# Projecting queries and keys in chunks of 128 columns, with a new order of all engines

**Trace summary.** How to read it: one execution, slowest core, us unless ns; L and a number is a source line. 1 busy time by engine, 2 the same in 40 slices (tenths; PEclk the granted TensorE clock), 3 DMA queues, 4 the chain that set the end, 5 groups by cost and what they waited for, 6 DMA issues and landing times.

```text
span 194.4 us, 3044 instructions; the slowest of 8 cores (191.2 to 194.4 us)
## 1 busy us (share of the span) xinstructions
PE 168.3 (87%) x986; PEld 118.7 (61%) x986; DVE 160.8 (83%) x337; ACT 118.3 (61%) x342; POOL 51.2 (26%) x65
## 2 busy tenths in 40 slices
PE   1896999989899999998999999999989981295992
PEld 1452694555544599978997868678556441163661
DVE  1379969999999989978959699575999998979981
ACT  2145714704616586995797986885779946246561
POOL 1204000423203376222226222004426046206100
PEclk9999579999999999999999999999999998569699
DMA  5998899720010128980011110000000000000002
GB/s 111 220 316 272 303 311 296 273 62 0 5 54 0 54 54 231 268 311 7 2 19 40 55 47 10 0 0 0 2 5 0 0 0 0 0 0 0 3 0 108
DMA packets 7635, 16.72 MB, mean 86 GB/s; under 512 B 818, under 2 KB 1203, under 8 KB 7620
## 3 DMA queue, kind: packets, MB, share of 16 engines
q1 hardware_dynamic: 7620, 16.53, 27.9%
HBM read 16.00 MB, written 0.52 MB: 85 GB/s over the span
## 4 chain that ended last, share of the span: by engine, by line
PE 43%; DVE 31%; DMA 9%; issue 7%; ACT 5%; SPq 2%; POOL 1%; DVEq 0%; ACTq 0%; POOLq 0%
DMA u_raw<-in_W 9%; PE bank L724 7%; PE bank L779 5%; PE bank L670 5%; PE bank L949 4%; PE bank L580 4%; PE bank L676 3%; DVE wprod L521 3%; PE bank L742 2%; PE bank L919 2%; PE bank L765 2%; PE bank L564 2%; DVE u_q L343 2%; DVE f_q L1064 2%; ACT u_x L325 2%
## 5 line engine op out<-in xcount | busy, mean ns | idle before, releaser
L317 POOL TENSOR_TENSOR u_diag<-ident,u_largest 128x512 bf16<-128x512 bf16 x28 | 33.0, 1184 | 84.9 <-PE bank L358 59.7
L325 ACT ACTIVATE u_x<-u_raw,u_inv 128x128 f32<-128x128 bf16 x112 | 34.9, 395 | 3.0 <-DVE u_inv L308 2.6
L724 PE MATMUL bank<-a_nT,wqkv 128*96 128x128 f32 x256 | 30.1, 273 | 0.5 <-ACT a_nT L798 0.5
L724 PEld LDWEIGHTS bank<-a_nT,wqkv 128*96 128x96 f32 x256 | 28.6, 163 | 1.2 <-ACT a_nT L798 0.6
L779 PE MATMUL bank<-wo,a_o 128*128 128x512 f32 x48 | 22.3, 593 | 0.0
L367 ACT CAST w<-bank 128x512 fp32r<-128x512 f32 x28 | 16.3, 581 | 8.3 <-PE bank L358 8.2
L293 DVE TENSOR_REDUCE u_abs<-u_raw 128x8 bf16<-128x1024 bf16 x14 | 17.0, 1211 | 3.7 <-DMA u_raw<-in_W 3.7
L343 DVE TENSOR_TENSOR u_q<-u_x,u_power 128x1024 bf16<-128x1024 f32 x14 | 18.7, 1341 | 0.1
L358 PE MATMUL bank<-u_diag,u_q 128*128 128x128 bf16 x112 | 11.3, 226 | 3.6 <-ACT w L367 1.8
L335 DVE TENSOR_SCALAR u_power<-u_x 128x1024 uint16<-128x1024 uint16 x14 | 10.6, 756 | 4.4 <-ACT u_x L325 4.4
L358 PEld LDWEIGHTS bank<-u_diag,u_q 128*128 128x128 bf16 x112 | 8.5, 101 | 8.3 <-issue 5.9
(11 more groups left out here) (147 smaller groups left out, 343.5 us busy)
## 6 DMA issues: line engine op xcount, KB each, us to landing
u_raw<-in_W SPq DMA_DIRECT2D x14, 256.0 KB, 3.5
wqkv<-in_Wqkv SPq DMA_DIRECT2D x1, 3072.0 KB, 22.2
wo<-in_Wo SPq DMA_DIRECT2D x1, 3072.0 KB, 15.3
wqkv<-in_Wqkv SPq DMA_DIRECT2D x1, 1536.0 KB, 13.4
low_b<-in_B SPq DMA_DIRECT2D x1, 1024.0 KB, 15.4
low_a<-in_A SPq DMA_DIRECT2D x1, 1024.0 KB, 16.3
a_ctx<-in_ctxT SPq DMA_DIRECT2D x1, 768.0 KB, 9.0
xs<-in_x SPq DMA_DIRECT2D x2, 256.0 KB, 4.0
```

The source lines that it names most:

```text
L317: pool.tensor_tensor(u_diag[:, u % 2, part, :], ident16[:, :].unsqueeze(1).broadcast_to([P, KD, P]), spread(u_largest[:, u, part]), ALU.mu ...
L325: last = act.activation(u_x[:, u % XRING, c, :], u_raw[:, u % RING, c, :], ACT.Copy, scale=u_inv[:, u, c:c + 1])
L724: last = pe.matmul(bank[n % 2][0:HD, h * P:(h + 1) * P], wqkv[:, c, at:at + HD], a_nT[:, c, :], start=(c == 0), stop=(c == KD - 1))
```

**Old kernel.**

- time, median of 3 runs: 198.3 us (196.02 to 198.79)
- the profiled execution: time, span of its slowest core: 196.23 us, 194.4 us
- spans of the 8 cores: 191.2 to 194.4 us
- TensorE (PE) busy: 168.3 us (87%), 986 matmul records
- TensorE weight load (PEld) busy: 118.7 us (61%)
- VectorE (DVE) busy: 160.8 us (83%), 337 instructions
- ScalarE (ACT) busy: 118.3 us (61%), 342 instructions
- GpSimd (POOL) busy: 51.2 us (26%), 65 instructions
- chain that ended last: PE 43%, DVE 31%, DMA 9%, issue 7%, ACT 5%

**Computes.**

```python
H, KV, HD = (16, 4, 96)
G = H // KV
hidden = jnp.concatenate([context, latents], axis=1)
q = (latents @ Wq.T).reshape(b, q_len, H, HD)
k = (hidden @ Wk.T).reshape(b, s_len, KV, HD)
v = (hidden @ Wv.T).reshape(b, s_len, KV, HD)
scores = jnp.einsum('bkgqd,bksd->bkgqs', q, k) * scale   # q: (b, KV, G, q_len, HD)
attn = jax.nn.softmax(scores.astype(jnp.float32), axis=-1)
out = jnp.einsum('bkgqs,bksd->bkgqd', attn, v)
return out @ Wo.T
```

**Change tried.** The four heads of a group, 4x96 columns, are projected as three chunks of 128 columns: a chunk holds one whole head (96 columns) and a third (32 columns) of the fourth head. The columns of the query and key weights are put in that order on the host, as those of the output projection were already. The keys of the four groups are taken the same way. ScalarE then gathers the result with one copy of the three whole heads and three copies of thirds of 32 partitions. The lists of all engines and of the loads are put in a new order.

```diff
             def keys(pe, to, tokens):
-                for g in range(KV):
-                    at = Q + g * HD
+                for m in range(GROUP - 1):
+                    at = Q + m * P
                     for c in range(KD):
-                        last = pe.matmul(to[0:HD, g * P:(g + 1) * P], wqkv[:, c, at:at + HD], tokens(c),
+                        last = pe.matmul(to[:, m * P:(m + 1) * P], wqkv[:, c, at:at + P], tokens(c),
                                          start=(c == 0), stop=(c == KD - 1))
...
-            def queries(pe, t, g, heads):
+            def queries(pe, t, g, m):
...
-                for h in heads:
-                    at = (g * GROUP + h) * HD
-                    for c in range(KD):
-                        last = pe.matmul(bank[n % 2][0:HD, h * P:(h + 1) * P], wqkv[:, c, at:at + HD], a_nT[:, c, :],
-                                         start=(c == 0), stop=(c == KD - 1))
-                if heads[-1] == GROUP - 1:
+                at = (g * (GROUP - 1) + m) * P
+                for c in range(KD):
+                    last = pe.matmul(bank[n % 2][:, m * P:(m + 1) * P], wqkv[:, c, at:at + P], a_nT[:, c, :],
+                                     start=(c == 0), stop=(c == KD - 1))
+                if m == GROUP - 2:
                     last.then_inc(attn_q, 1)
...
         class attn_act:
+            def keys(act, source, to):
+                source = by_head(source[:, 0:(GROUP - 1) * P])
+                act.copy(to[:, 0:GROUP - 1, :, :], source[0:HD, :, :, :])
+                for m in range(GROUP - 1):
+                    last = act.copy(to[m * THIRD:(m + 1) * THIRD, GROUP - 1, :, :], source[HD:P, m, :, :])
+                return last
+
             def keys_context(act, t):
                 act.wait_ge(attn_kc, t + 1)
-                act.copy(a_k[:, t, :, 1:3, :], bank[6][0:HD, :].rearrange("p (g b s) -> p g b s", b=2, s=SEQ))\
-                   .then_inc(attn_kc_sb, 1)
+                attn_act.keys(act, bank[6], a_k[:, t, :, 1:3, :]).then_inc(attn_kc_sb, 1)
...
             def queries(act, t, g):
...
-                act.copy(a_q[:, n % 2, :, :, :].rearrange("p b h q -> p h b q"), by_head(bank[n % 2][0:HD, :]))\
-                   .then_inc(attn_q_sb, 1)
+                source = by_head(bank[n % 2][:, 0:(GROUP - 1) * P])
+                to = a_q[:, n % 2, :, :, :].rearrange("p b h q -> p h b q")
+                act.copy(to[:, 0:GROUP - 1, :, :], source[0:HD, :, :, :])
+                for m in range(GROUP - 1):
+                    last = act.copy(to[m * THIRD:(m + 1) * THIRD, GROUP - 1, :, :], source[HD:P, m, :, :])
+                last.then_inc(attn_q_sb, 1)
...
         @block.sync
...
             load.tokens(sp, 0)
+            load.raw(sp, 0)
+            load.table(sp, "of_context", "of_context", context_table_loaded)
             load.router_keys(sp)
-            load.table(sp, "of_context", "of_context", context_table_loaded)
             load.rows_of_context(sp, 0)
             load.tokens(sp, 1)
             load.table(sp, "of_tokens", "of_tokens", tokens_table_loaded)
-            load.raw(sp, 0)
-            load.unit_matrix(sp)
...
         @block.vector
...
             ffn_dve.hidden(dve, 0, 0)
             ffn_dve.hidden(dve, 0, 1)
+            ffn_dve.rounded(dve, 0, 0)
+            prep.rounded(dve, 12)
             ffn_dve.hidden(dve, 0, 2)
+            ffn_dve.rounded(dve, 0, 1)
             ffn_dve.hidden(dve, 0, 3)
-            ffn_dve.rounded(dve, 0, 0)
-            ffn_dve.rounded(dve, 0, 1)
...
             ffn_dve.hidden(dve, 1, 0)
             ffn_dve.hidden(dve, 1, 1)
+            ffn_dve.rounded(dve, 1, 0)
             ffn_dve.hidden(dve, 1, 2)
+            ffn_dve.rounded(dve, 1, 1)
             ffn_dve.hidden(dve, 1, 3)
-            ffn_dve.rounded(dve, 1, 0)
-            ffn_dve.rounded(dve, 1, 1)
```

More of the change, by code:

```diff
@@ L801, in keys_rows @@
                 act.wait_ge(attn_kx, t + 1)
-                act.copy(a_k[:, t, :, 0:4:3, :], bank[5][0:HD, :].rearrange("p (g b s) -> p g b s", b=2, s=SEQ))\
-                   .then_inc(attn_kx_sb, 1)
+                attn_act.keys(act, bank[5], a_k[:, t, :, 0:4:3, :]).then_inc(attn_kx_sb, 1)
             def values_rows(act, t):
@@ L1186, in _ @@
             load.raw(sp, 7)
+            load.biases(sp)
+            load.w_o(sp)
             load.raw(sp, 8)
-            load.w_o(sp)
             load.raw(sp, 9)
@@ L1192, in _ @@
             load.raw(sp, 12)
-            load.biases(sp)
             load.raw(sp, 13)
@@ L1278, in _ @@
             moe_pe.turn_x(pe, 1)
+            moe_pe.turn_z(pe, 0)
+            moe_pe.score(pe, 1)
+            moe_pe.times_a(pe, 1, (0, 1))
             prep.turn(pe, 0, 1)
-            moe_pe.turn_z(pe, 0)
-            moe_pe.times_a(pe, 1, (0, 1))
-            moe_pe.score(pe, 1)
             moe_pe.times_a(pe, 1, (2, 3))
+            prep.turn(pe, 1, 0)
             moe_pe.times_b(pe, 0)
             moe_pe.turn_z(pe, 1)
-            prep.turn(pe, 1, 0)
+            prep.turn(pe, 1, 1)
             moe_pe.times_b(pe, 1)
-            prep.turn(pe, 1, 1)
-            attn_pe.values_context(pe, 1)
+            prep.turn(pe, 2, 0)
             attn_pe.turn_x(pe, 0)
-            prep.turn(pe, 2, 0)
-            attn_pe.queries(pe, 0, 0, (0, 1))
             prep.turn(pe, 2, 1)
+            attn_pe.queries(pe, 0, 0, 0)
             attn_pe.keys_rows(pe, 0)
             prep.turn(pe, 3, 0)
-            attn_pe.queries(pe, 0, 0, (2, 3))
+            attn_pe.queries(pe, 0, 0, 1)
+            attn_pe.queries(pe, 0, 0, 2)
+            attn_pe.queries(pe, 0, 1, 0)
+            attn_pe.queries(pe, 0, 1, 1)
             prep.turn(pe, 3, 1)
-            attn_pe.queries(pe, 0, 1, (0, 1))
+            attn_pe.queries(pe, 0, 1, 2)
+            attn_pe.score(pe, 0, 0)
             prep.turn(pe, 4, 0)
-            attn_pe.score(pe, 0, 0)
-            attn_pe.queries(pe, 0, 1, (2, 3))
-            attn_pe.queries(pe, 0, 2, (0, 1))
+            attn_pe.queries(pe, 0, 2, 0)
+            attn_pe.queries(pe, 0, 2, 1)
+            attn_pe.queries(pe, 0, 2, 2)
+            prep.turn(pe, 4, 1)
             attn_pe.score(pe, 0, 1)
-            prep.turn(pe, 4, 1)
             attn_pe.values_rows(pe, 0)
-            attn_pe.queries(pe, 0, 2, (2, 3))
-            attn_pe.queries(pe, 0, 3, (0, 1))
+            attn_pe.turn_p(pe, 0, 0)
+            attn_pe.queries(pe, 0, 3, 0)
+            attn_pe.queries(pe, 0, 3, 1)
             prep.turn(pe, 5, 0)
-            attn_pe.turn_p(pe, 0, 0)
-            attn_pe.queries(pe, 0, 3, (2, 3))
-            attn_pe.turn_p(pe, 0, 1)
+            attn_pe.queries(pe, 0, 3, 2)
             attn_pe.turn_x(pe, 1)
@@ L1315, in _ @@
             attn_pe.score(pe, 0, 2)
+            attn_pe.queries(pe, 1, 0, 0)
             attn_pe.keys_rows(pe, 1)
-            attn_pe.queries(pe, 1, 0, (0, 1))
+            attn_pe.turn_p(pe, 0, 1)
             prep.turn(pe, 6, 0)
+            attn_pe.output(pe, 0, 0, 0)
+            attn_pe.queries(pe, 1, 0, 1)
             attn_pe.attend(pe, 0, 1)
             attn_pe.score(pe, 0, 3)
-            attn_pe.output(pe, 0, 0, 0)
             prep.turn(pe, 6, 1)
-            attn_pe.queries(pe, 1, 0, (2, 3))
+            attn_pe.output(pe, 0, 0, 1)
+            attn_pe.queries(pe, 1, 0, 2)
             prep.turn(pe, 7, 0)
-            attn_pe.turn_p(pe, 0, 2)
[L1326 to L1331, removed]
+            attn_pe.queries(pe, 1, 1, 0)
+            attn_pe.queries(pe, 1, 1, 1)
+            prep.turn(pe, 7, 1)
+            attn_pe.output(pe, 0, 0, 2)
+            attn_pe.output(pe, 0, 1, 0)
+            attn_pe.turn_p(pe, 0, 2)
+            attn_pe.values_rows(pe, 1)
+            attn_pe.output(pe, 0, 1, 1)
             prep.turn(pe, 8, 0)
             attn_pe.attend(pe, 0, 2)
-            attn_pe.output(pe, 0, 1, 0)
-            attn_pe.output(pe, 0, 1, 1)
+            attn_pe.queries(pe, 1, 1, 2)
+            attn_pe.turn_p(pe, 0, 3)
             attn_pe.output(pe, 0, 1, 2)
             prep.turn(pe, 8, 1)
-            attn_pe.turn_p(pe, 0, 3)
-            attn_pe.queries(pe, 1, 2, (0, 1))
-            attn_pe.queries(pe, 1, 2, (2, 3))
+            attn_pe.score(pe, 1, 0)
             attn_pe.output(pe, 0, 2, 0)
+            prep.turn(pe, 9, 0)
             attn_pe.attend(pe, 0, 3)
+            attn_pe.output(pe, 0, 2, 1)
             attn_pe.score(pe, 1, 1)
-            attn_pe.turn_p(pe, 1, 0)
-            attn_pe.output(pe, 0, 2, 1)
             attn_pe.output(pe, 0, 2, 2)
+            attn_pe.queries(pe, 1, 2, 0)
             attn_pe.output(pe, 0, 3, 0)
@@ L1349, in _ @@
             attn_pe.output(pe, 0, 3, 2)
-            attn_pe.score(pe, 1, 2)
[L1351 to L1355, removed]
+            prep.turn(pe, 9, 1)
+            attn_pe.turn_p(pe, 1, 0)
+            attn_pe.queries(pe, 1, 2, 1)
+            attn_pe.queries(pe, 1, 2, 2)
+            attn_pe.queries(pe, 1, 3, 0)
+            attn_pe.queries(pe, 1, 3, 1)
```

(115 more changed lines are left out.)

223 lines of the change are left out of this document (107 added, 116 removed).

**Predicted.** The prediction took TensorE to bound the projections and VectorE the tail. From 198.3 us it took 5.5 us net, out of 8.7 us saved on TensorE, only partly arriving, and perhaps a microsecond from the order: 192.8 us, range 187.5 to 197.5.

**Outcome.** Change in run time: -5.4%.

The changed kernel takes 186.72 us (median of 4 runs, 185.48 to 187.83) against 198.55 us before (4 runs). The ratio is 0.9457, with a 95% interval of 0.930 to 0.961: 10.8 us less by the ratio. The profiled execution took 186.47 us, with a span of 184.7 us (before: 196.23 and 194.4 us).

A forecast was written before the change was run, and what follows sets the result against it.

The forecast's parts named there:

- That TensorE bounds the attention: From 100 to 140 us TensorE is busy 20.00 us of each 20, so work taken from it there is time.
- the two stretches: 100 to 120 and 120 to 140 us, said to hold nearly all of the changed projections, with TensorE full.
- That a 128-column weight tile costs what a 96-column one does: Query matmuls took 109 ns each at 96 columns, score matmuls 111 ns at 128, so width costs next to nothing.
- Ten groups of 8 records saved: Queries and keys of the rows: each group falls from 32 to 24 records, saving 0.87 us, 8.7 us in all.
- That four copies cost ScalarE 7.9 us: Gathering a group takes 1,239 ns in place of 583, 0.66 us more, 7.9 us over 12 groups.
- the discount: Not all of 8.7 us reaches the end, as VectorE is nearly full and holds the tail; 5.5 us net taken.
- "a microsecond" for the new order: The new order starts the last feed-forward rounding earlier, which may give a microsecond.
- VectorE's tail: From 160 to 180 us VectorE is busy 17.43 us against TensorE's 9.55; the tail hangs on VectorE's unchanged work.
- the earlier rounding in the tail: The last feed-forward rounding starts earlier in the new order, which may give a microsecond.
- The two terms: TensorE's 8.7 us saving, not all reaching the end, and perhaps a microsecond from the new order; 5.5 us net.
- The way to the other side: Short copies before the score and waiting queues eat the gain: about 199 us; chances 0.32 within 2%, 0.08 slower.

**Why it got faster, and what the prediction had right and wrong.**

**The main cause.** Projecting in chunks of 128 columns takes some 8 us of matmuls off a TensorE that is full throughout the attention, and the new lists of TensorE, ScalarE and VectorE let that pass to the end. Neither does it alone. Chunks in the old order: ratio 1.000 to before. New order with the old projections: 0.986. Both: 0.946. In the new order the chunks took TensorE's busy time in the attention from 68.0 to 60.1 us and left its idle time at 1.2 us, and the attention fell from 69.2 to 61.3 us. In the old order TensorE's busy time there fell by 6.6 us on one core (71.15 to 64.55), but its idle time grew from 0.5 to 5.7 us, so that the attention lost 1.3 us only. With the chunks, the new lists of the three compute engines and the old loads, the attention took 60.7 us and the kernel 190.3 us.

**That TensorE bounds the attention** was right, though it was read from too little: the two stretches that were called nearly all of the changed projections, 100 to 140 us, hold 119 of their 384 records. Over the whole attention of that core TensorE was busy 71.3 of 72.4 us. The waiting that appeared once its work was cut in the old order shows that other engines' steps stood right behind its old pace.

**That a 128-column weight tile costs what a 96-column one does** was right within 3%: 109 ns a record before, 112 ns after. Ten groups of 8 records saved were put at 8.7 us within the attention; by the measured paces a group is 3.50 - 2.68 = 0.82 us, ten are 8.2 us, and 7.9 us arrived. The mean weight load grew from 163 to 192 ns, but the loads overlap the matmuls, whose pace moved by 3 ns. The Trainium skill ("TensorE: Matmul & The Clock Gate", LDWEIGHTS (loading the stationary operand)) has a weight load take its columns divided by 1.2, in ns; an estimate from that rule is 80 and 107 ns. This trace agrees with the difference and not with the durations, which are about 85 ns longer here.

**That four copies cost ScalarE 7.9 us** was right (118.3 to 126.4 us busy). Whether they touch the end, the prediction left to the order, and that was right too. Replacing the four by one of the old shape left the attention of the changed kernel as it was (61.2 against 61.3 us), with no gain of the whole kernel clear of the noise (ratio 0.939 against 0.946, the intervals overlap); in the old order it took 2.0 us off the attention and 1.8 us off the kernel by the ratios.

**The step that failed is the discount.** The prediction held that not all of the 8.7 us saved on TensorE would reach the end, since VectorE was nearly full and bounds the end of the kernel, and gave back "a microsecond" for the new order. The sum of 5.5 us holds a discount of some 4.2 us that was worked out from no row. Measured were 10.8 us by the ratio, nearly twice the forecast: 187.5 us from its own start of 198.3 us, at the very edge of its range of 187.5 to 197.5, and 186.7 us as the plain median, below it. Three things stand in its place.

- There was no discount. In the new order TensorE waits for VectorE 0.7 us in the whole attention, with the old projections and with the chunks alike, and 7.9 of 8.2 us arrived. VectorE's tail was read rightly (from the feed-forward's start to the end 59.9 us before and 60.1 us after), but it comes behind the attention and takes nothing from a saving there.
- The new order by itself was worth 2.8 us (1.9 to 3.6), and not where the prediction looked: the earlier rounding in the tail gave nothing. The attention's 2.6 us by the order are a move, as the context values of the second tile (2.64 us) stood inside the attention before and stand ahead of it now. What the order alone gained is mostly that the slowest core came nearer to the others: it went from 195.7 to 192.7 us, the median core from 192.8 to 191.9.
- The two terms were set side by side as a sum, where the runs show that one needs the other. A discount would have been right, and far too small, for the chunks in the old order, which gained nothing; there TensorE waited 3.4 us for steps of VectorE. These waits are absent in the new order, where VectorE is 88% busy in the attention (53.9 of 61.3 us). So a share near full told little about whether VectorE would hold TensorE back. Its busy time fell as well, though (160.8 to 152.5 us over the kernel, the same 337 instructions), and no run parts that from the new places of its steps.

**The way to the other side** (the short copies stand between the last query matmul and the score, queues wait on each other, about 199 us) did not come for the change, but it fits the chunks in the old order: 198.0 us, with TensorE waiting 1.9 us for the copies of keys and queries and 3.4 us for VectorE on one core. Its price was close; the copies, named first, were the smaller part.

**What stays open.** Which steps of the new lists matter is only partly known. In the old order, moving the second tile's normalisation and one group's softmax weights ahead of two steps of weight preparation gave a ratio of 0.989, one copy in place of four 0.991. Both together gave 0.972 by the three fastest of twelve executions and 0.986 by the median of all. The attention then took 68.0 us against 61.3 us in the changed kernel, and 2.6 of these 6.7 us are time in which TensorE is idle; on the core looked at, all of the waiting beyond 0.5 us was for VectorE's rounded weights and softmax weights. No run exchanged the list of one compute engine alone, so the difference is not assigned to single steps. Open is also why the attention starts at such different times on the cores in the old order (60.0 to 62.5 us before, 59.3 to 64.0 us with the chunks).

**What to carry to other kernels.**

Where every engine runs a fixed list, a saving on the engine that bounds may be worth nothing until the others' lists are moved up to its new pace (here the ratio was 1.000 in the old order and 0.946 in the new one): judge an edit of the work and a new order as one change, and test each alone to learn what each is worth. A full engine in the page doesn't say how far behind it the next ones stand; look at how late their handoffs come, not at their shares. When a stage gets shorter, ask first whether work was moved out of it, and look at the slowest core and the median one apart. Where the heads that a projection gives are narrower than the array, packing them into whole weight tiles cuts the number of matmuls in proportion (four to three here), and the width itself was nearly free at these shapes (109 against 112 ns a record).

**What the runs showed of the hardware.**

TensorE's clock fell where the chunks alone made it wait. On the slowest core of the kernel with the chunks in the old order the granted clock is 0.76 in a stretch of 7 us, a mix of the two levels, 1.2 and 2.4 GHz, after full clock from 50 us on (length, busy time of TensorE, its weight load, VectorE, ScalarE and GpSimd, granted clock, DMA share, GB/s):

```profile
90.00:97.00 7.00, 5.06 (x29) 4.33 (x28) 4.36 (x10) 4.73 (x16) 2.07 (x2) 0.76 0.02 5
97.00:107.00 10.00, 10.00 (x81) 8.75 (x80) 8.27 (x11) 8.41 (x29) 3.92 (x3) 1.00 0.08 26
107.00:113.00 6.00, 4.04 (x19) 3.09 (x19) 5.08 (x10) 5.87 (x21) 1.98 (x2) 0.77 0.13 29
```

TensorE's timeline of that core there (start, us, instruction, idle before it and what ended it), with the same instruction 8 us later at full clock:

```profile
92.20 0.66 PE L749 MATMUL bank<-ident_sb,a_p 128*128 128x128 f32 x4 [1.94 <-DVE a_p L880]
93.51 1.97 PE L764 MATMUL bank<-a_pT,a_v 128*96 128x256 f32 x4
...
101.48 1.05 PE L764 MATMUL bank<-a_pT,a_v 128*96 128x256 f32 x4
```

A wait of 1.94 us is followed by matmuls of 1.97 us in place of 1.05. The clock fell again after a wait of 1.43 us at 110 us. That core needed 73.8 us for the attention where the cores at full clock needed 70.3 to 70.9; TensorE was busy 67.8 us in it in place of 64.5, 3.2 us more after two waits of 3.4 us together, so here the waits cost about as much again. One other core, whose wait at the same place was 2.18 us, fell as well (0.83 from 90 to 100 us), and its later wait of 1.43 us left the clock at 1.00. On the six other cores that first wait was 1.1 to 1.74 us and the clock stayed at 1.00; the longest of them:

```profile
90.40 0.66 PE L749 MATMUL bank<-ident_sb,a_p 128*128 128x128 f32 x4 [1.74 <-DVE a_p L880]
```

The Trainium skill ("TensorE: Matmul & The Clock Gate", What's actually happening) says that the clock follows how busy the array has been lately; the rows agree, as the clock in the attention fell only behind waits.

The cores of one execution don't start the attention together: it began between 60.0 and 62.5 us before, between 59.3 and 64.0 us with the chunks in the old order, and between 60.7 and 62.4 us with the whole change, where it then took 61.3 us on all eight. The slowest core sets the time, and it is 2 to 3 us behind the median core (medians over the executions: 2.8 us before, 2.6 us with the chunks in the old order, 2.4 us with the change). With the new order and the old projections it is 1.1 us behind.
